# Reordering TensorE's last half steps of attention, and asking for the last w1 blocks ahead of three bias additions

## The diff under test

- TensorE: projection 21 moves from half step 64, behind scores 31 and AV 28, to half step 63, directly behind projection 20. The first-layer units 0 and 1 now stand ahead of AV 30 (before: unit 0 behind it, unit 1 in the next half step).
- GpSimd: the loads of w1 blocks 8 to 15 are listed ahead of the bias additions of tiles 13 to 15.
- SyncE: the load of tile 15 of x moves from half step 65 to half step 66, behind the last transpose of the probabilities (`p_dma(63)`).

```diff
@@ constants
+PE_WO = {i: (w,) for i, w in WO_BY_HS.items() if i != 64}
+PE_WO[63] = (20, 21)
@@ sync_program
             if U_DMA <= i - 3 < NU:
                 p_dma(e, i - 3)
+            if i == 66:
+                xa_load(e, 15)
             if i in X1_BY_HS and X1_BY_HS[i] < 11:
                 x1_dma(e, X1_BY_HS[i])
...
-            if i in LOADS_BY_HS:
+            if i in LOADS_BY_HS and LOADS_BY_HS[i] < 15:
                 xa_load(e, LOADS_BY_HS[i])
@@ gpsimd_program
-        for t in range(13, 16):
-            add_bout(e, t)
         b, v = pt_at(63)
         e.wait_ge(sem[f"pt{b}"], v)
         for f in range(8, 16):
             w1_load(e, f)
+        for t in range(13, 16):
+            add_bout(e, t)
@@ tensor_program
-            if i in WO_BY_HS:
-                wo_unit(WO_BY_HS[i])
+            for w in PE_WO.get(i, ()):
+                wo_unit(w)
...
             if i == 66:
+                h_unit(0)
+                h_unit(1)
                 av_pair(30)
-                h_unit(0)
             if i == 67:
-                for n in range(1, 5):
+                for n in range(2, 5):
                     h_unit(n)
                 av_pair(31)
```

## The computation

```python
x = L0_attn_x                                   # (8, 2048, 1024)
# attention: 16 heads of 64, 8 chunks of 256 tokens
q, k, v = split(x @ Wqkv.T)
lam = sigmoid(relu(log_pos @ Wl1.T + bl1) @ Wl2.T + bl2).T
scores = einsum('bhnqd,bhnkd->bhnqk', qc, kc) * dh ** -0.5 * lam
out = einsum('bhnqk,bhnkd->bhnqd', softmax(scores), vc)
x = layernorm(x + out @ Wout.T + bout)
# feed-forward, expert 7 of 8
probs = softmax(x @ Wr.T)
h = gelu(x @ W1[7] + b1[7])                     # 1024 -> 4096
x = layernorm(x + (h @ W2[7] + b2[7]) * probs[:, 7:8])
```

## Baseline

| what | value |
|---|---|
| median of 3 runs | 742.94 us (741.75 to 828.02) |
| profiled execution, its time | 744.71 us |
| its span, core 0, the slowest | 743.2 us |
| spans of cores 1 to 7 | 736.8 to 738.9 us |
| TensorE busy | 726.6 us (98%) |
| VectorE, ScalarE, GpSimd busy | 333.1, 302.9, 214.2 us |
| `pts<-pex` transposes between 230 and 310 us, median from issue to landing | 4.6 us |
| mean granted clock of core 0, of the other cores | 0.992, 0.997 to 0.999 |

### Profiler output for the unedited kernel

How to read it: one execution, slowest core, us unless ns; L and a number is a source line. 1 busy time by engine, 2 the same in 40 slices (tenths; PEclk the granted TensorE clock), 3 DMA queues, 4 the chain that set the end, 5 groups by cost and what they waited for, 6 DMA issues and landing times.

```text
span 743.2 us, 12342 instructions; the slowest of 8 cores (736.8 to 743.2 us)
## 1 busy us (share of the span) xinstructions
PE 726.6 (98%) x3835; PEld 335.3 (45%) x3835; DVE 333.1 (45%) x701; ACT 302.9 (41%) x793; POOL 214.2 (29%) x396
## 2 busy tenths in 40 slices
PE   8899999999999998999999999999999999999996
PEld 3555444444444443444444444444444444444443
DVE  1576667767767762340000434433000000777775
ACT  6677856776765673223334211221433442000001
POOL 9254776666566783004012000002200000000000
PEclk9999999999999999899999999999999999999998
DMA  9998996798799999429949344344940000343442
GB/s 153 174 166 173 194 160 112 176 178 163 143 163 172 181 250 134 68 85 164 190 72 152 118 169 157 134 163 127 192 80 0 1 1 1 113 149 136 170 154 102
DMA packets 103840, 100.12 MB, mean 135 GB/s; under 512 B 75488, under 2 KB 75744, under 8 KB 103776
## 3 DMA queue, kind: packets, MB, share of 16 engines
q1 hardware_dynamic: 88656, 69.70, 37.6%
q0 software_dynamic: 14832, 28.84, 25.4%
q10 hardware_dynamic: 288, 0.79, 0.3%
HBM read 85.15 MB, written 25.17 MB: 148 GB/s over the span
## 4 chain that ended last, share of the span: by engine, by line
PE 90%; DMA 5%; POOL 2%; issue 1%; DVE 1%; ACT 1%; DVEq 0%; ACTq 0%; POOLq 0%
PE b_ps L452 36%; PE sc_ps L452 30%; PE tr_ps L452 13%; PE av_ps L452 9%; DMA wqkvT<-wv 3%; DMA w1h<-w 2%; PE tr_ps L618 1%; POOL xring L447 1%; ACT pex L893 0%; POOL pex L393 0%; DVE nm L1001 0%; POOL wqkvT L332 0%; POOL xres L447 0%; POOL w1h L428 0%; DVE bns L1039 0%
## 5 line engine op out<-in xcount | busy, mean ns | idle before, releaser
L452 PE MATMUL sc_ps<-x1T,w1h 128*128 128x512 bf16 x1024 | 226.0, 382 | 3.3 <-DMA w1h<-w 3.3
L452 PEld LDWEIGHTS sc_ps<-x1T,w1h 128*128 128x128 bf16 x1024 | 100.5, 98 | 126.5 <-issue 8.4
L393 POOL TENSOR_SCALAR pex<-pex,rr 128x256 bf16<-128x256 bf16 x256 | 117.2, 475 | 94.5 <-DVE rr L970 94.2
L893 ACT ACTIVATE pex<-sc_ps,nm 128x256 bf16<-128x256 f32 x256 | 118.0, 482 | 60.8 <-DVE nm L1001 60.8
L888 ACT ACTIVATE hT<-sc_ps,cst_sb 128x512 bf16<-128x512 f32 x64 | 43.8, 687 | 81.4 <-PE sc_ps L452 81.3
L452 PE MATMUL b_ps<-xT,wqkvT 128*128 128x512 bf16 x320 | 75.8, 379 | 0.5 <-ACT vtok L915 0.4
L452 PE MATMUL b_ps<-wqkvT,xT 128*128 128x512 bf16 (+2 forms) x288 | 58.9, 349 | 2.3 <-DMA wqkvT<-wv 2.3
L452 PE MATMUL b_ps<-woT,aoT 128*128 128x512 bf16 x256 | 60.3, 379 | 0.0
L452 PE MATMUL b_ps<-w2h,hT 128*128 128x512 bf16 x256 | 56.6, 379 | 0.0
L893 ACT ACTIVATION_READ_ACCUMULATOR pex<-sc_ps,nm 128x1 f32 x256 | 55.1, 215 | 0.0
L1108 DVE SCALAR_TENSOR_TENSOR xres<-tr_ps,p,xres 128x512 f32<-128x512 f32 x4 | 3.0, 747 | 113.2 <-PE tr_ps L452 113.2
(11 more groups left out here) (134 smaller groups left out, 825.7 us busy)
## 6 DMA issues: line engine op xcount, KB each, us to landing
z1d<-xring SPq DMA_DIRECT2D x18, 512.0 KB, 3.2
w1h<-w POOLq DMA_DIRECT2D x32, 256.0 KB, 5.0
w2h<-w POOLq DMA_DIRECT2D x32, 256.0 KB, 18.0
xres<-z1d SPq DMA_DIRECT2D x16, 512.0 KB, 4.1
xring<-z1d SPq DMA_DIRECT2D x16, 512.0 KB, 3.9
z1d<-xres SPq DMA_DIRECT2D x14, 512.0 KB, 2.9
xring<-x SPq DMA_DIRECT2D x10, 512.0 KB, 5.1
wqkvT<-wqk POOLq DMA_DIRECT2D x16, 256.0 KB, 29.6
```

The costliest lines, as they stand in the source:

```text
L393: k = e.tensor_scalar(q, q, rr[:, (u % 2) * 4 + j:(u % 2) * 4 + j + 1], 1.0, ALU.mult, ALU.mult)
L452: return e.matmul(out, lhsT, rhs, start=start, stop=stop, skip_group_check=True)
L893: return e.activation(pex[:, (u % 4) * 1024 + j * 256:(u % 4) * 1024 + j * 256 + 256], sc_ps[:, (u % 2) * 1024 + j * 256:(u % 2) * 1024 + ...
```

## Expected

TensorE, busy 98% of the span, was the bound. Reordering 0.8 us everywhere, w1 wait 6.1 us on core 0 only: next slowest core ends at 738.1 us span; median 742.94 less 4 gives 739.0 us, range 736.8 to 742.6.

## On the chip

About level: a run takes 0.35% less time than it did.

The changed kernel takes 738.74 us (median of 22 runs). The kernel before, run again beside it, takes 740.94 us (22 runs; the 742.94 us that stand ahead of the prediction were the median of its first three). The ratio is 0.9965, with a 95% interval of 0.9952 to 0.9978: faster by about 2.6 us by the ratio, 2.2 us by the medians.

A forecast was written before the change was run, and what follows sets the result against it.

The forecast's parts named there:

- the wait for w1 on one core: First-layer matmuls on core 0: earlier w1 loads remove 3.3 us of waiting and 2.8 us of half clock, 6.1 us.
- the next slowest core: Core at 738.9 us, TensorE busy through 285 to 300 us; less 0.8 us it sets the end at 738.1 us.
- the reordering: TensorE from half step 63: moved projection and two first-layer units fill waits, 0.8 us net on every core.
- the wait for the transposed probabilities ahead of AV 30: TensorE's wait for the P transpose at AV 30, taken as 0.42 us, hidden by two first-layer units.
- That give-back: Part of the projection's gain comes back: VectorE's AV casts sit behind row maxima and the next AV waits; no size.
- The requests: w1's last eight blocks, requested from 281.14 us before, would be asked for at about 277 us, 4 us sooner.
- The moved additions: Bias additions now behind the w1 requests: needed only after 290 us, so they stay off the path.
- The strongest way to the other side: Weight loads share DMA engines with x1 transposes and z stores; one core waits again, at low clock: 744.0 us.

## Afterwards

### Why the prediction was right, and where its sum was wrong

**What made the kernel faster.** Two things, and it takes both. TensorE's order at the end of attention takes 1.7 us of idle time from the typical core; the earlier requests for w1 keep the slowest core from losing it again to a wait for w1. The stretch from the last q projection to the second layer took 142.8 to 143.6 us on seven cores of the kernel before, and takes 141.1 to 141.3 us on seven of eight cores after, with 142.3 us on the other. Before, each of the seven stood idle 1.2 to 1.3 us for the exponentials and 0.5 to 1.8 us for the last but one pair of transposed probabilities; after, seven of eight stand 0.8 to 0.9 us for a cast of VectorE and for no other engine. With that order alone the kernel took 1.0007 of the time before (0.9991 to 1.0023): seven of eight cores then waited for blocks of w1, the median core won 1.1 us and the slowest lost 1.1 us. With the requests alone it took 0.9989 (0.9975 to 1.0002): the median core did not move, and the slowest won 1.0 us. Neither alone is told from nothing. Both together give 0.9965 (0.9952 to 0.9978): the median core goes from 737.4 to 735.7 us, the slowest from 739.2 to 737.0 us. So on top of the requests the order is worth 1.7 us on the median core and 1.2 us on the slowest; on top of the order the requests are worth 0.6 and 3.3 us.

**The time and the direction held, the time in part by luck.** Forecast were 739.0 us, between 736.8 and 742.6, and no change above 2%; measured were 738.74 us. The gain was forecast at 4 us from a median of 742.94 us, and is 2.2 us from one of 740.94 us, because the first three runs of the kernel before lay high. A start 2.0 us too high and a gain 1.8 us too large cancel. The sum that led there had both of its terms in the wrong size.

**The term that was too big: the wait for w1 on one core.** The forecast put 6.1 us on it, 3.3 us of waiting and 2.8 us of half clock behind it, and let it set the end until the next slowest core took over, so that most of its gain hung on this term. The wait was real, and its price read rightly. In this size it was rare: in 33 executions of the kernel before, only 2 of 264 core spans come with a mean clock under 0.995, as core 0's 0.992 did. What the earlier requests won alone was 1.0 us on the slowest core, from 739.2 to 738.2 us. Its cost at the clock is seen in core 0 of the kernel before (stretches of 4 us from 292 to 308 us; the clock granted is the number behind the count of POOL):

```profile
292.00:296.00 4.00, 0.81 (x4) 0.20 (x2) 2.27 (x7) 0.00 (x0) 0.00 (x0) 0.88 1.16 195
296.00:300.00 4.00, 3.86 (x10) 1.38 (x11) 1.66 (x6) 0.19 (x1) 0.26 (x1) 0.50 0.74 205
300.00:304.00 4.00, 4.00 (x16) 1.65 (x15) 0.00 (x0) 1.18 (x2) 0.00 (x0) 0.77 1.29 67
304.00:308.00 4.00, 4.00 (x20) 1.77 (x19) 1.39 (x2) 0.85 (x2) 0.00 (x0) 1.00 0.00 1
```

TensorE idles 3.3 us, and the clock granted then is 0.50 of full speed, 1.2 GHz of 2.4; it is back at 1.00 from 304 us on. The Trainium skill, TensorE: Matmul & The Clock Gate, What's actually happening, says that throttled is the default state and that activity releases it; the rows agree, with 0.50 right behind the idle time and 1.00 after busy time. Waits of up to 1.5 us at a time, in the run of the order alone, brought no such drop: the mean clock of those cores stayed at 0.997 to 0.999. The wait of 2.37 us on core 7 of the changed kernel did, with 0.57 in the stretch behind it.

**The term that was too small: the reordering.** The forecast gave it 0.8 us on every core; it is 1.7 us with the requests early (the stage is 142.8 us with the requests alone and 141.1 us with both, medians of eight cores); the whole change is worth 2.1 us (143.2 us before, the median of the seven cores other than core 0). The failed step is the wait for the transposed probabilities ahead of AV 30. It was taken as 0.42 us from core 0, the only core whose timeline was read, and is 1.1 to 1.8 us on six others. Core 0 was the exception, one of two cores that got them early. With AV 30 put back in front of the first-layer units the stage took 142.5 us, 1.4 us more; with only the projection put back it took 141.57 us, 0.47 us more. The two first-layer units ahead of AV 30 are the larger part, and the moved projection, which fills the longer wait on core 0, the smaller: VectorE's cast behind the row maxima gives 0.77 of its 1.23 us back. That give-back was forecast, without a size.

**The requests.** They were forecast 4 us sooner and went out at 276.99 instead of 281.14 us on core 0. Before, the slowest block landed 18.8 us behind its request on core 0, and 12.9 us on core 4 of the same execution (the blocks of w1 asked for between 270 and 300 us, core 0 and then core 4):

```profile
DMA to landing us min/median/max: 3.9/15.0/18.8
```

```profile
DMA to landing us min/median/max: 3.7/7.9/12.9
```

So the margin is set by how the loads fare among the transposes and stores in flight, and 4 us of it were enough: no core of the four profiled executions with the early requests waits for w1. That the two kinds of traffic slow each other was not isolated by a run. The Trainium skill, DMA: Bandwidth & Descriptors, Issuing engines are not separate DMA queues, says that transfers of the scalar, sync and gpsimd engines interleave on the same 16 DMA engines; the spread of 12.9 to 18.8 us fits that, and does not prove it.

**The moved additions.** They were forecast to be off the path, and are: TensorE waits for nothing behind them on any core of the profile after. The strongest way to the other side, a core that still waits for w1 at 744.0 us, did not come about with the requests early. With the order alone the kernel moved that way, to 741.99 us beside 740.92 us, but not clear of noise and with no core of its profile at the low clock.

**Left open.** Whether the x load behind the last transpose adds to the earlier requests was not tried apart from the order on GpSimd. Core 1 of the profile after still waits 2.0 us for transposed probabilities, now at AV 29 (stage 142.28 us), and the slowest core of that execution, core 7, came to the stage some 4 us late because of its wait of 2.37 us for exponentials near 95 us and the low clock behind it. Core 7 of the run without the two units ahead of AV 30 shows the same, with 2.1 us. Why those exponentials came late, and how often they do, stays open.

### What to carry to other kernels

Waits in series on one engine hide each other: a core that is late at the first is on time for the second. Taking the first away (here 1.7 us) moves the second onto the path unless its transfer is asked for earlier too, so the two must be judged together. When the metric is the slowest of several cores, read each wait on all of them before sizing it, since the slowest core of one execution shows its own accident and not the wait that the others share, and see how often the accident comes before giving it microseconds. Neither kind is to be left out: of the 2.2 us that the slowest core won here, the early requests alone made 1.0 us and the shared waits the rest.

### What the runs showed of the hardware

The blocks of w1, 256 KB each and asked for within some 4.3 us, took 3.9 to 18.8 us to land on one core and 3.7 to 12.9 us on another, in the same execution and program. A wait of 3.3 us on TensorE left it at 0.50 of its clock for the next 4 us, and a wait of 2.37 us was followed by 0.57 over 4 us. Waits of 0.6 and 1.35 us, one soon behind the other, and one of 1.95 us on another core, did not change the clock granted.
